# A two-layer attention and feed-forward kernel on one core: two per-layer pipelines with a feed-forward phase after each, turned into one pipeline of 32 items with the norm and the feed-forward as stages of it

**Profiler page.** One profiled execution on the slowest core, in us unless ns is written; L12 is line 12 of the kernel. 1 busy time (PEld: TensorE's weight loads), 2 busy tenths in 40 slices (PEclk: granted clock), 3 DMA queues, 4 the chain that ended last, 5 costly groups with the idle time before them and its releaser, 6 DMA issues.

```text
span 448.0 us, 7968 instructions
## 1 busy us (share of the span) xinstructions
PE 387.7 (87%) x2504; PEld 255.6 (57%) x2504; DVE 338.1 (75%) x1212; ACT 299.5 (67%) x986; POOL 205.3 (46%) x229
## 2 busy tenths in 40 slices
PE   0687677899999999988779977999999999966995
PEld 0465553466776776766434335776776776653442
DVE  2678747799999999996124589999999999732345
ACT  2345643489988989987442337989988989764225
POOL 6261103486676676772100055676775775620000
PEclk9968985899999999999989989999999999999999
DMA  7910000000000000000000000000000000000003
GB/s 161 326 23 2 0 2 0 0 1 3 1 1 2 1 2 1 1 2 1 0 1 0 0 0 3 0 2 3 0 1 2 1 2 1 2 0 2 0 0 94
DMA packets 10263, 7.25 MB, mean 16 GB/s; under 512 B 3245, under 2 KB 9431, under 8 KB 10222
## 3 DMA queue, kind: packets, MB, share of 16 engines
q1 hardware_dynamic: 8590, 5.63, 4.5%
q0 software_dynamic: 832, 1.12, 1.2%
q10 hardware_dynamic: 800, 0.00, 0.1%
HBM read 5.70 MB, written 1.05 MB: 15 GB/s over the span
## 4 chain that ended last, share of the span: by engine, by line
PE 77%; DVE 12%; ACT 6%; issue 3%; DMA 1%; SPq 0%; DVEq 0%; ACTq 0%
PE ps L386 19%; PE ps L511 10%; PE ps L559 7%; PE ps L535 7%; PE ps L566 7%; PE ps L546 7%; PE ps L521 6%; PE ps L618 5%; PE ps L575 3%; PE ps L571 2%; PE ps L450 1%; DMA wo_s<-in_L_xattn_Wo_dram 1%; ACT pT L762 1%; PE ps L422 1%; DVE pp L986 1%
## 5 line engine op out<-in xcount | busy, mean ns | idle before, releaser
L386 PE MATMUL ps<-wqkv_raw,xs 128*128 128x512 f32 x192 | 107.8, 650 | 10.6 <-DVE shared L970 10.6
L340 POOL TENSOR_TENSOR pp<-pp,pri 128x512 f32<-128x512 f32 x64 | 66.5, 1040 | 93.5 <-DVE pri L993 93.5
L757 ACT ACTIVATE pp<-pp,nm 128x128 f32<-128x128 f32 x256 | 99.2, 390 | 10.1 <-DVE nm L986 10.1
L347 POOL TENSOR_TENSOR shared<-shared 128x512 f32<-128x512 f32 x64 | 81.3, 1273 | 0.0
L986 DVE CUSTOM_DVE_ANT_0 pp<-ps,msk,rr 128x128 f32<-128x128 f32 x256 | 72.3, 347 | 0.7 <-issue 0.7
L511 PE MATMUL ps<-hn,w1g 128*128 128x512 f32 (+1 forms) x96 | 48.6, 628 | 6.1 <-DVE uu L1062 6.1
L757 ACT ACTIVATION_READ_ACCUMULATOR pp<-pp,nm 128x1 f32 x256 | 48.2, 188 | 0.0
L386 PEld LDWEIGHTS ps<-wqkv_raw,xs 128*128 128x128 f32 x192 | 31.0, 199 | 25.9 <-DVE shared L970 17.1
L968 DVE TENSOR_TENSOR shared<-ps,ctab 128x512 f32<-128x512 f32 x64 | 43.0, 672 | 2.6 <-ACT sqr L668 2.6
L970 DVE TENSOR_TENSOR shared<-ps,stab 128x512 f32<-128x512 f32 x64 | 43.6, 681 | 0.0
L1062 DVE SCALAR_TENSOR_TENSOR uu<-ps,b_all,gl 128x512 f32<-128x512 f32 (+1 forms) x24 | 17.6, 748 | 33.6 <-ACT gl L825 33.6
(11 more groups left out here) (118 smaller groups left out, 672.0 us busy)
## 6 DMA issues: line engine op xcount, KB each, us to landing
wqkv_raw<-in_L_ffn_wqkv_dram SPq DMA_DIRECT2D x1, 1536.0 KB, 14.6
out_dram<-shared SPq DMA_DIRECT2D x4, 256.0 KB, 2.5
w_raw<-in_L_ffn_w_dram SPq DMA_DIRECT2D x1, 682.0 KB
xt<-in_x_dram SPq DMA_DIRECT2D x2, 256.0 KB, 4.5
xt<-in_x_dram SPq DMA_DIRECT2D x1, 512.0 KB, 11.2
wo_raw<-in_L_ffn_wo_dram SPq DMA_DIRECT2D x1, 512.0 KB
ct<-in_ctx_dram POOLq DMA_DIRECT2D x1, 360.0 KB, 9.4
w_raw<-in_L_ffn_w_dram SPq DMA_DIRECT2D x2, 128.0 KB
```

Of the source, the lines that this page charges most:

```text
L340: T(pp[m.j][:, a, :, :], pp[m.j][:, a, :, :], pri[m.j][:, a * 4:a * 4 + 4].unsqueeze(2).to_broadcast([128, PAIRS, 128]), ALU.mult).then_in ...
L347: T(cs[m.j][:, part], cs[m.j][:, part], sn[m.j][:, part], ALU.add).then_inc((aq_done, ak_done)[s], 1)
L386: mm(ps[:, part, :], xs[:, m.b, 0:N], wqkv_raw[:, m.layer, part * INNER:(part + 1) * INNER], start=True, stop=True).then_inc((q_ps, k_ps, ...
L757: A(pp[m.j][:, a, c, :], pp[m.j][:, a, c, :], ACT.Exp, bias=nm[m.j][:, a * 4 + c:a * 4 + c + 1], scale=-1.0, accum_out=psum_[m.j][:, a * 4 ...
```

**Timings so far.**

| what | value |
|---|---|
| median of 3 runs | 449.15 us (448.59 to 449.56) |
| the profiled execution | 449.79 us, span 448.0 us |
| TensorE matmul (PE) busy | 387.7 us, 87% of the span |
| VectorE (DVE) busy | 338.1 us, 75% |
| ScalarE (ACT) busy | 299.5 us, 67% |
| GpSimd (POOL) busy | 205.3 us, 46% |
| chain that ended last, by engine | PE 77%, DVE 12%, ACT 6%, issue 3% |

**Reference program.**

```python
x = x + tanh(g_xattn) * xattn(_layernorm(x), ctx_768, ...)
x = x + tanh(g_ffn) * ffn(_layernorm(x), ...)          # two of these layers:
def _layer(x, wqkv, qs, ksc, wo, lg, lb, w1, b1, w2, b2):
    h = shift_token(x)                     # half of the features one token later
    q, k, v = jnp.split(h @ wqkv, 3, axis=-1)          # 3 x 512 columns
    q, k = l2norm(q) * qs, l2norm(k) * ksc
    q, k = rotary_xpos(q, k)
    o = local_attention(q, k, v)           # 8 heads of 64, softmax in a window of 64
    x = x + o @ wo
    h = shift_token(x)
    h = (h - h.mean(-1)) / jnp.sqrt(h.var(-1) + 1e-05) * lg + lb
    a, g = jnp.split(h @ w1 + b1, 2, axis=-1)          # 2 x 341 columns
    return x + (a * gelu(g)) @ w2 + b2
```

**Change tried.** The two layers become one pipeline of 32 items (batch and layer). The norm works on four batches at once, and it and the feed-forward of a group of four batches are placed into steps n = 4G+4 to 4G+7 of the same pipeline. The feed-forward's first products now take two pairs of banks, which the pipeline also uses (TQ and TK for chunks 0 and 2, QB and KB for chunk 1); v is projected into TQ, and the accumulator of the norm and of the second products has a bank of its own. The normalised h is multiplied on GpSimd instead of VectorE; VectorE copies the deviation out of PSUM instead. The transposes of q, k and of the softmax weights are cut into row tiles: 16 transposes of 64 rows each instead of 8 of 128 rows, the upper rows into one bank and the lower into the other, and ScalarE copies both banks out (before, VectorE copied k). Of the second layer the update writes the unshifted tile itself, so the separate copies on ScalarE go. The gelu table is loaded and put back once a group. The work of each item is otherwise the same.

The deletions mostly stand in the listing above; of the new code the core is:

```diff
-        QB, KB, VB, TQ, TK, SA, SB, OB = range(8)
-        FB = 6
-        Y, DEV, VAR = slice(0, N), slice(N, 2 * N), slice(2 * N, 3 * N)
+        QB, KB, FB, TQ, TK, SA, SB, OB = range(8)
+        HA, HG = (TQ, QB, TQ), (TK, KB, TK)
+        Y = slice(0, N)
...
-        class Batch:
...
...
+        ITEMS = DEPTH * B
+        GROUPS = ITEMS // GB
+        class Item:
+            def __init__(self, i):
+                self.i = i
+                self.layer, self.b = divmod(i, B)
+                self.j = i % 2
+        def pipeline(step, first, end, before={}):
+            for n in range(first, end):
                 before.get(n, lambda: None)()
+                step(n, lambda d: Item(n + d), lambda d: 0 <= n + d < ITEMS)
+        def group_at(n, late):
+            G, left = divmod(n - late, GB)
+            return G if left == 0 and 0 <= G < GROUPS else None
...
+            def normed_h(G):
+                pool.wait_ge(rstd_ready, G + 1)
+                h = hn[:, G % NG * GB:(G % NG + 1) * GB, :].rearrange("p b n -> p (b n)")
+                T(h, h, rstd[:], ALU.mult).then_inc(hn_ready, 1)
+            def step(n, at, on):
                 if on(0):
+                    normalise(at(0), 0)
+                if on(3):
+                    rotate(at(3), 1)
+                    clamped(at(3))
+                if (G := group_at(n, 6)) is not None:
+                    normed_h(G)
+                if on(3):
+                    unit_k(at(3))
+                if on(4):
+                    rotate(at(4), 0)
                 if on(1):
+                    normalise(at(1), 1)
+            pipeline(step, -4, ITEMS + 3)
...
+            def project_q(m, n):
                 if m.b % GB == 0 and m.layer == 0:
                     pe.wait_ge(x_out, 2 * (m.b // GB) + 2)
                 elif m.b % GB == 0:
+                    pe.wait_ge(f_upd, 2 * (m.b // GB) + 4)
+                if m.i > 0:
+                    pe.wait_ge(tq_done, m.i)
+                if (G := group_at(n, 7)) is not None:
+                    pe.wait_ge(u_ready[1], G + 1)
+                qkv(m, 0, QB)
+            def project_k(m, n):
+                if m.i > 0:
                     pe.wait_ge(tk_done, m.i)
+                if (G := group_at(n, 6)) is not None:
+                    pe.wait_ge(gl_ready[1], G + 1)
+                qkv(m, 1, KB)
+            def project_v(m, n):
+                pe.wait_ge(lo_ready, min(m.i + 2, ITEMS))
+                if m.i > 0:
                     pe.wait_ge(v_ready, m.i)
+                if (G := group_at(n, 7)) is not None:
+                    pe.wait_ge(u_ready[2], G + 1)
+                qkv(m, 2, TQ)
...
+            def hidden(G, c, n):
                 o, m = CH[c]
+                layer, g = divmod(G, NG)
                 hg = hn[:, g * GB:(g + 1) * GB, :].rearrange("p b n -> p (b n)")
+                if c == 0:
+                    pe.wait_ge(hn_ready, G + 1)
+                    pe.wait_ge(layer_w1, layer + 1)
+                    pe.wait_ge(lo_ready, min(n + 4, ITEMS))
+                    pe.wait_ge(hi_ready, min(n + 4, ITEMS))
+                    pe.wait_ge(v_ready, min(n + 2, ITEMS))
+                elif c == 1:
+                    pe.wait_ge(tq_done, min(n + 6, ITEMS))
+                    pe.wait_ge(tk_done, min(n + 5, ITEMS))
+                if c < 2 and G > 0:
+                    pe.wait_ge(u_ready[2 if c == 0 else 1], G)
+                    pe.wait_ge(gl_ready[2 if c == 0 else 1], G)
+                elif c == 2:
+                    pe.wait_ge(u_ready[0], G + 1)
+                    pe.wait_ge(gl_ready[0], G + 1)
+                mm(ps[0:m, HA[c], :], w1g[:, layer, o:o + m], hg, start=True, stop=True)
+                mm(ps[0:m, HG[c], :], w1g[:, layer, HID + o:HID + o + m], hg, start=True, stop=True).then_inc(g_ps[c], 1)
+            def back(G, c):
+                o, m = CH[c]
+                pe.wait_ge(u_ready[c], G + 1)
+                mm(ps[:, FB, :], w2_raw[0:m, G // NG, c, :], uu[0:m, c, :],
+                   start=(c == 0), stop=(c == 2)).then_inc(f_acc[c], 1)
+            def row_tiles(t, bank, done):
+                for c in range(2 * PAIRS):
+                    for u, r in enumerate((slice(0, 64), slice(64, 128))):
+                        last = tr(ps[:, bank + u, c * 64:c * 64 + 64], t(c)[r, :], idn[r, r])
+                last.then_inc(done, 1)
+            def rows_T(m, n):
+                if m.i > 0:
+                    pe.wait_ge(lo_ready, m.i)
+                    pe.wait_ge(hi_ready, m.i)
+                if m.i > 1:
+                    pe.wait_ge(v_ready, m.i - 1)
+                if (G := group_at(n, 7)) is not None:
+                    pe.wait_ge(u_ready[2], G + 1)
+                    pe.wait_ge(gl_ready[2], G + 1)
+                pe.wait_ge(aq_done, m.i + 1)
+                pe.wait_ge(mk_done, m.i + 1)
+                row_tiles(lambda c: cs[m.j][:, c * 128:(c + 1) * 128], TQ, rT_ps)
             def scores_(m):
+                pe.wait_ge(lo_ready, m.i + 1)
+                pe.wait_ge(hi_ready, m.i + 1)
+                if m.i >= 2:
+                    pe.wait_ge(pt_ready[0], m.i - 1)
+                    pe.wait_ge(pt_ready[1], m.i - 1)
+                elif m.i > 0:
                     pe.wait_ge(nm_done[0], m.i)
                     pe.wait_ge(nm_done[1], m.i)
                 for c in range(PAIRS):
                     for a in range(2):
                         r = slice(a * 64, a * 64 + 64)
+                        last = mm(ps[:, SA + a, c * 128:(c + 1) * 128], rT[m.j][r, c, :], rT[m.j][r, PAIRS + c, :], start=True, stop=True)
                 last.then_inc(s_ps, 1)
+            def weights_T(m):
+                if m.i + 1 < ITEMS:
+                    pe.wait_ge(nm_done[0], m.i + 2)
+                    pe.wait_ge(nm_done[1], m.i + 2)
                 else:
+                    pe.wait_ge(pt_ready[0], m.i)
+                    pe.wait_ge(pt_ready[1], m.i)
+                pe.wait_ge(pn_ready[0], m.i + 1)
+                pe.wait_ge(pn_ready[1], m.i + 1)
+                row_tiles(lambda c: pp[m.j][:, c // PAIRS, c % PAIRS, :], SA, pt_ps)
...
+            def deviation(G):
+                g = G % NG
+                pe.wait_ge(x_upd, 2 * GB * (G + 1))
+                if G > 0:
+                    pe.wait_ge(f_upd, 2 * G + 2)
+                if G > NG:
+                    pe.wait_ge(ot_ready, G - NG)
+                mm(quad(ps[:, FB, :]), cen[:], xs[:, g * GB:(g + 1) * GB, 0:N], start=True, stop=True).then_inc(m_ps, 1)
+            def variance(G):
+                pe.wait_ge(dv_out, G + 1)
+                mm(ps[:, FB, :], ones[:], dsq[:], start=True, stop=True).then_inc(var_ps, 1)
+            def final_T(g):
+                pe.wait_ge(f_upd, 2 * (NG + g) + 4)
+                for i in range(GB):
+                    last = tr(ps[:, FB, i * 128:(i + 1) * 128], stg[g][:, i, :], idn[:])
+                last.then_inc(st_T, 1)
+            def step(n, at, on):
+                if on(1):
+                    project_v(at(1), n)
+                if (G := group_at(n, 5)) is not None:
+                    variance(G)
+                if (G := group_at(n, 7)) is not None:
+                    back(G, 1)
                 if on(2):
+                    scores_(at(2))
+                if on(3):
+                    rows_T(at(3), n)
+                if on(0):
+                    attend(at(0))
+                if (G := group_at(n, 4)) is not None:
+                    deviation(G)
+                if on(5):
+                    project_q(at(5), n)
+                if (G := group_at(n, 7)) is not None:
+                    back(G, 2)
+                if (G := group_at(n, 6)) is not None:
+                    hidden(G, 0, n)
                 if on(0):
                     out_proj(at(0))
                 if on(1):
+                    weights_T(at(1))
+                if (G := group_at(n, 6)) is not None:
+                    hidden(G, 1, n)
+                    hidden(G, 2, n)
+                    back(G, 0)
                 if on(5):
+                    project_k(at(5), n)
+                if (G := group_at(n, 7)) is not None and G >= NG:
+                    final_T(G - NG)
+            pipeline(step, -5, ITEMS + 4, before={-3: lambda: out_T(NG - 1)})
...
             def weights_out(m, a):
+                act.wait_ge(pt_ps, m.i + 1)
+                A(pT[m.j][:, :, a * 64:a * 64 + 64], ps[:, SA + a, :].rearrange("p (c n) -> p c n", n=64), ACT.Copy).then_inc(pt_ready[a], 1)
             def heads_out(m):
                 act.wait_ge(o_ps, m.i + 1)
                 A(oT[m.j][:].rearrange("p c n -> p (c n)"), ps[:, OB, :], ACT.Copy).then_inc(oT_ready, 1)
+            def rows_out(m, u):
+                act.wait_ge(rT_ps, m.i + 1)
+                A(rT[m.j][:, :, u * 64:u * 64 + 64], ps[:, TQ + u, :].rearrange("p (c n) -> p c n", n=64),
+                  ACT.Copy).then_inc((lo_ready, hi_ready)[u], 1)
+            def dev_square(G):
```

(154 more changed lines are left out.)

246 lines of the change are left out of this document (30 added, 216 removed).

**Outcome.** New time over old: 0.9207, so faster.

The changed kernel takes 413.17 us (411.6 to 415.71) against 449.0 us (448.59 to 449.56) beside it: ratio 0.9207, 95% interval 0.9159 to 0.9254, so 36 us less. That later figure is the level to which the experiments are compared.

What follows compares the result with a forecast made beforehand. The prediction took TensorE to bound the kernel, with ScalarE close. Its terms gave 449 - 29 + 12 - 6 - 5 + 8 = 429 us, put a little lower at 427, range 403 to 450 with 8 chances in 10.

Steps and rivals of the forecast that it cites:

- TensorE sets the pace before and after: Steady pipeline: TensorE sets the pace, 8.32 us a batch before; 9.8 us an item after, above ScalarE.
- 328 us of work: Kernel before, about 70 us to the end: 32 x 8.32 = 266 us plus 62 us of feed-forward products.
- The merge saves the drain and fill between the layers: Between the layers: the merged pipeline fills the gap, 29 us taken off the 50 us lost.
- a lonelier last group: End of the kernel: last group's norm, feed-forward, transposes and store run with nothing beside them, 12 us put back.
- Row-tiled transposes: Transpose sets: half of the present 0.88 us, or held to the scores' 1.09 us; 5 us saved in all.
- The norm by four batches: Norm on TensorE: 0.2 us saved an item, 6 us in all.
- Waits in the group steps: Group steps: chunk 2 needs banks that gelu and gate of chunk 0 must free; 8 us added over eight groups.
- ScalarE close behind: ScalarE in the merged pipeline: from 7.5 us a batch to about 8.9 us an item, under TensorE's 9.8.
- The feared period of 10.8 us: Merged pipeline: three engines wait on each other's order, period 10.8 us an item, 454 us; slower had chance 0.15.
- the 50 us that all edges lose: Kernel before, about 70 us to the end: about 50 of 378 us lost in filling, draining and dependent chains.

Runs made afterwards that it cites:

- That later figure: The changed kernel, unaltered, run again later beside three of the variants: 413.12 us, ratio 0.921 to the kernel before.

**Why the prediction was right.**

The forecast was 427 us within 403 to 450; 413 was measured, on the forecast side and in the range. Its size was short: 22 us of gain were forecast and 36 measured. The two causes of the 36 are that the pipeline runs on across the layer boundary, 17.8 us, and that the row-tiled transposes run in pairs, 14.3 us. The forecast had the first right in its net size, counted the second at a third of it, and set 8 us aside for waits that did not come. An item below is one batch in one layer, 32 in all.

- **TensorE sets the pace before and after.** It said so, with 9.8 us an item for the merged pipeline. The trace shows 9.7, but that is not a hit of its sum: 328 us of work less 6 and 5 plus 8 of waits, over 32 items, is 10.2. The two terms that make the difference are named below. With 0.89 us more TensorE work an item the kernel took 440.09 us: 27.0 of the 28.5 us added came out at the end.
- **The merge saves the drain and fill between the layers, less a lonelier last group.** It had 29 off and 12 back, 17 net. With the pipeline cut at the layer boundary alone the kernel took 430.9 us instead of 413.1: 17.8 us. This is one main cause of the gain. The sum of the forecast, redone with what was measured, says the same: outside the 32 items and the first 70 us the kernel before lost 51 us (449 - 70 - 328), the changed one 33 (413 - 70 - 32 x 9.7). Only the net is shown. Neither 29 nor 12 was measured alone, and TensorE's idle time does not bear them out singly: 13.7 us of it lay between 200 and 300 us in the kernel before, and the last group did not add any (13.0 us from 390 us to the end before, 11.2 us from 372 us after). How the 17 divides is open, and as far as the two were off they cancelled, which is luck.
- **Row-tiled transposes.** This was the term that was mis-sized: 5 us were counted, out of fear that 16 small transposes keep the pace of 16 records of the scores, 1.09 us a set. A set takes 0.50 to 0.71 us, the two of a step without norm and feed-forward 1.35 instead of 1.91, of which 0.19 is lost again in the product behind them. With whole transposes alone put back the kernel took 427.47 us: 14.3 us. This is the other main cause. They are fast only in pairs, an upper one beside a lower one: the same row tiles issued as eight upper and then eight lower ones took 0.88 to 0.94 us a set and the kernel 429.24 us. The Trainium skill says under "TensorEngine Tiling (Array Packing)", Key Properties, that different tiles can run in parallel; the trace agrees, 0.71 against 0.88 us for a set of q and k.
- **The norm by four batches.** 6 us were counted. Its products take 1.05 + 0.86 us a group where four items before took 4 x (0.22 + 0.42), which saves 0.65 us a group and 5 us in all on TensorE. Not all of that arrived: a group of four items with whole transposes takes 40.6 us where the kernel before needed 41.0, 3 us over eight groups. With merge and tiles both undone the kernel took 447.62 against 448.8 us, 1.2 us less than before. No run changed the norm alone.
- **Waits in the group steps.** 8 us were set aside for feed-forward chunks that need shared banks. They did not come: between 169 and 212 us the chain that ended last is TensorE but for 0.3%, and from 210 to 300 us TensorE is busy for 89.76 of 90 us. Leaving out the 8 us and sizing the transposes by 14 would have given 412 us.
- **ScalarE close behind.** 8.9 us an item were forecast, 8.7 are there. It was called under TensorE's pace, which holds; yet it is not free. One more copy of 0.59 us an item on ScalarE took the kernel from 413.1 to 422.94 us, one of 0.69 us on VectorE to 425.89 us, each about half of the added work. In a plain step of 7.50 us ScalarE is busy for 7.33. The feared period of 10.8 us, with three engines waiting on each other's order, did not come about.

Of the 36 us about 18 are the merge and 14 the paired row tiles; with both taken out the kernel took 34.5 us more, so they hardly interact. All the rest of the change, the feed-forward between the items of its own layer included, brought about 1 us net; what pays is that the pipeline runs on across the layer boundary. The 1 to 2 us that remain lie within the scatter of these runs and were not taken apart further.

**What to carry to other kernels.**

Where TensorE is busy without a gap, a pipeline over all layers is worth what the drain and fill between two layers cost beyond the work done in them: here 18 us of 449, not the 50 us that all edges lose. Transposes cut into two halves of rows pay only if the halves alternate in program order (here they also wrote to different banks, which no run varied), and part of their gain goes to the next whole-array product. Before giving an evicting engine more to do because its busy share leaves room, add one dummy copy and time it: at 8.7 of 9.7 us busy an item, about half of what was added came out at the end. An average over steps of 7.5 and 13 us hides that the short ones have hardly any room.

**What the hardware showed that was not expected.**

- A whole-array product of 512 columns takes 0.86 us, but 1.05 or 1.06 us right behind the attention products or a row-tiled set; behind whole transposes it takes 0.86. The price of 0.19 us came once more in each plain step of the changed kernel (k and v together 1.91 instead of 1.72 us). The Trainium skill says under "TensorEngine Tiling (Array Packing)", Key Properties, that a change of tiling mode drains TensorE; the trace agrees in kind. Whole transposes show it from the other side, 1.02 us a set behind the row-tiled scores and 0.87 behind the output projection. A row-tiled set took 0.50 us behind the scores, which use the same halves of rows, where nothing held it up; 0.71 behind the same scores where it started 0.02 to 0.16 us late; and 0.64 behind the output projection. Not every such 0.16 to 0.19 us is a change of tiling: the output projection takes 1.05 instead of 0.89 us behind a whole-array product where its first weight load (0.19 us) had to wait for ScalarE's copy.
- At the end of the kernel the granted clock fell to 0.50 (1.2 GHz) after TensorE had been busy for 2.38 of the 4 us from 384 to 388, and deviation and variance of the last group took 1.60 and 2.08 us. Six products that nobody reads held it at 1.00, and the two took 1.02 and 1.12 us. The kernel as a whole took 411.23 instead of 413.1 us, a gain about as large as the scatter of the runs.
- At the start, 4.35 us of small products were moved out of the way of the first projection. VectorE could take up its result only 1.9 us earlier, since it was busy with other work. TensorE had gaps (2.49 of 4 us busy), the clock fell from 1.00 to 0.50, and the next two projections took 3.78 us. The full pipeline started 0.9 us earlier, and the kernel took 411.55 instead of 413.12 us.
